# Sharing the input of an attention stage over four engines, moving its operands from SBUF to SBUF, and filling TensorE's waits with constant products

## The diff under test

- The row statistics are taken by VectorE alone with `bn_stats` and `bn_aggr`; the Square passes of ScalarE go. Blocks 1 to 3 are normalised by GpSimd.
- Of the three parts of q and k, the first and second are written by ScalarE, the remainder by VectorE, the third by GpSimd. VectorE makes the second and the third part of the last block. The values leave PSUM by ScalarE, and GpSimd adds their bias in SBUF.
- `kx` and `qx` go. The stacks are filled from the parts in SBUF, for one head and one part at a time (15 transfers a head), by SyncE, and for head 1 by ScalarE. The later groups of four heads are issued after heads 1 and 2 and no longer after heads 2 and 6. The rotary tables are made from head 8 on (before: from head 4), since they overwrite the parts.
- TensorE multiplies a constant of ones, 128x128 by 128x512 in bf16, 14 times ahead of the first turn, and twice ahead of each maximum piece of the lead from the third on. Nothing uses the products.

```diff
-TABLES_FROM = 4
-STACKS_AFTER = {2: 2, 6: 3}
+TABLES_FROM = 8
+STACKS_AFTER = {1: 2, 2: 3}
+V_BANK = (5, 6, 4, 5)
+DENSE_FIRST = 14
...
+        def stack_part_k(eng, u, b, j):
+
+            rows = parts_k[b][u::H1, j].unsqueeze(1).to_broadcast([D1, 3, CB])
+            eng.dma_start(kst[24 * j:24 * j + 24, u // PER_GROUP, NB - 1 - b, u % PER_GROUP], rows).then_inc(
+                stack_late[stack_of(u)] if b < 2 or u >= PER_GROUP else stack_early[u], 16)
+
+        def stack_q(eng, u):
+
+            for j in range(3):
+                eng.dma_start(qst[24 * j:24 * j + 24, u // PER_GROUP, u % PER_GROUP], parts_q[u::H1]).then_inc(
+                    stack_late[stack_of(u)], 16)
...
SyncE:
-            write_k(0)
-            sp.wait_ge(q_parts_out, 48)
-            stack_q(0)
-            for b in range(NB):
-                if b + 1 < NB:
-                    write_k(b + 1)
-                sp.wait_ge(k_parts_out[b], 16)
-                stack_k(0, b)
+            first_stack_k(0)
+            sp.wait_ge(q_first_ready, 1)
+            sp.wait_ge(q_mid_ready, 1)
+            sp.wait_ge(q_low_ready, 1)
+            stack_q(sp, 0)
+            for b in range(1, NB):
+                first_stack_k(b)
+
+            def stacks(first, last):
+                for u in range(first, last):
+                    stack_q(sp, u)
+                    for b in range(NB):
+                        stack_k(u, b)
+
+            stacks(2, 2 * PER_GROUP)
...
GpSimd:
+            normalised_input(1)
+            normalised_input(2)
+            normalised_input(3)
+            low_part_k(0)
+            low_part_q()
+            low_part_k(1)
+            low_part_k(2)
             gp.dma_start(trik, a["c_tri_k"]).then_inc(tri_in, 16)
+            gp.wait_ge(b_v_in, 16)
+            for b in range(NB):
+                values_with_bias(b)
...
                 if u == TABLES_FROM - 1:
-                    gp.wait_ge(q_parts_out, 48)
-                    for b in range(NB):
-                        gp.wait_ge(k_parts_out[b], 16)
+                    for v in list(range(PER_GROUP)) + list(range(PER_GROUP, H1, PER_GROUP)):
+                        gp.wait_ge(stack_late[stack_of(v)], 16 * in_stack(v))
...
ScalarE:
-                for j in range(4):
-                    act.activation(zsq[:, j], x[:, 4 * n + j, :], ACT.Square, bias=stat[:, 1, 4 * n + j:4 * n + j + 1],
-                                   accum_out=stat[:, 3, 4 * n + j:4 * n + j + 1]).then_inc(x_square, 1)
...
+                act.activation(parts_k[b][:, 1], raw_k[:, b % 2], ACT.Copy).then_inc(k_mid_ready, 1)
...
TensorE:
+            def dense(to):
+                return mm(bank[:, to, :], dense_in[:, 0:P], dense_in, start=True, stop=True)
...
+            pe.wait_ge(dense_ready, 1)
+            for _ in range(DENSE_FIRST):
+                last = dense(7)
+            last.then_inc(dense_done, 1)
+            turn_input(0)
...
-            for item in order:
+            for n, item in enumerate(order):
                 what, g, *i = item
+                if what == "max" and n < LEAD + len(pieces()) and n >= 2:
+                    dense(6)
+                    dense(6)
...
VectorE:
-            def split(raw, parts, ready, before):
-
-                step(ve.tensor_tensor(raw, raw, parts[0], ALU.subtract))
-                ve.tensor_copy(parts[1], raw).then_inc(ready, 1)
-                ve.wait_ge(ready, before + 1)
-                ve.tensor_tensor(parts[2], raw, parts[1], ALU.subtract).then_inc(ready, 1)
...
+                for t in range(4 * n, 4 * n + 4):
+                    ve.bn_stats(stats[:, t], x[:, t, :]).then_inc(x_stats, 1)
+                ve.wait_ge(x_stats, 4 * b + 4)
+                for t in range(4 * n, 4 * n + 4):
+                    ve.bn_aggr(spread[:, t], stats[:, t]).then_inc(x_mean, 1)
...
+                ve.scalar_tensor_tensor(out=raw_k[:, b % 2], in0=bank[:, 2 + b % 2, :], scalar=b_qk[:, 1:2], in1=parts_k[b][:, 0],
+                                        op0=ALU.add, op1=ALU.subtract).then_inc(k_raw_read, 1)
```

More of the change, by code:

```diff
@@ L277, in build @@
         raw_q = table_room[:, 0:TQ]
-        parts_q = [table_room[:, TQ + TQ // 2 * i:TQ + TQ // 2 * (i + 1)].bitcast(BF16) for i in range(3)]
+        parts_q = table_room[:, TQ:TQ + 3 * TQ // 2].bitcast(BF16).rearrange("p (i t) -> p i t", i=3)
         parts_k = [table_room[:, 3 * TQ + 3 * CB // 2 * b:3 * TQ + 3 * CB // 2 * (b + 1)].bitcast(BF16).rearrange("p (j t) -> p j t", j=3)
@@ L316, in build @@
         triq = part(P, dt=BF16)
-        osum = part(H1, NQ, D1 + 1)
+        osum_room = part(H1 * NQ * (D1 + 1))
+        osum = osum_room.rearrange("p (h t d) -> p h t d", h=H1, t=NQ)
+        stats = osum_room[:, 0:6 * NT].rearrange("p (t s) -> p t s", s=6)
+        spread = osum_room[:, 6 * NT:8 * NT].rearrange("p (t s) -> p t s", s=2)
+        dense_in = osum_room[:, 8 * NT:8 * NT + TQ // 2].bitcast(BF16)
         rden = part(H1 * NQ)
@@ L376, in build @@
         k_norm = sem("k_norm")
-        k_parts_out = [sem(f"k_parts_out_{i}") for i in range(NB)]
-        k_parts_ready = sem("k_parts_ready")
+        k_mid_ready = sem("k_mid_ready")
+        k_low_ready = sem("k_low_ready")
+        k_last_mid = sem("k_last_mid")
+        k_last_low = sem("k_last_low")
         k_passed = sem("k_passed")
@@ L397, in build @@
         one_ready = sem("one_ready")
+        ones_ready = sem("ones_ready")
+        dense_ready = sem("dense_ready")
+        dense_done = sem("dense_done")
         p_share = sem("p_share")
@@ L412, in build @@
         q_norm = sem("q_norm")
-        q_parts_out = sem("q_parts_out")
-        q_parts_ready = sem("q_parts_ready")
+        q_mid_ready = sem("q_mid_ready")
+        q_low_ready = sem("q_low_ready")
         q_proj = sem("q_proj")
@@ L437, in build @@
         small_ready = sem("small_ready")
-        stack_early = [sem(f"stack_early_{i}") for i in range(GROUPS)]
-        stack_late = [sem(f"stack_late_{i}") for i in range(GROUPS)]
+        stack_early = [sem(f"stack_early_{i}") for i in range(PER_GROUP)]
+        stack_late = [sem(f"stack_late_{i}") for i in range(PER_GROUP + GROUPS - 1)]
         table_ready = sem("table_ready")
@@ L442, in build @@
         v_copied = sem("v_copied")
+        v_first_read = sem("v_first_read")
         v_passed = sem("v_passed")
@@ L473, in build @@
         x_rstd = sem("x_rstd")
-        x_square = sem("x_square")
+        x_stats = sem("x_stats")
+        xn_shared = sem("xn_shared")
         xc_read = sem("xc_read")
@@ L525, in biases, with stack_of, in_stack @@
                 eng.dma_start(b2[:, :], a["L0_ffn_b2"].rearrange("l c -> c l")).then_inc(bias_in, 16)
+        def stack_of(u):
+            return u if u < PER_GROUP else PER_GROUP + u // PER_GROUP - 1
+        def in_stack(u):
+            return 9 if u < PER_GROUP else 15 * PER_GROUP
+        def stack_part_k(eng, u, b, j):
[6 more added lines that the diff above has]
+                    stack_late[stack_of(u)], 16)
         def wait(eng, what, value):
@@ L564, in _ @@
                              a["x_rows"][CB * n:CB * n + CB].rearrange("(t p) c -> p t c", p=P)).then_inc(x_in[b], 16)
[L565 to L575, removed]
@@ L603, in stacks, with stack_k, first_stack_k @@
-            def stacks(g):
-                stack_q(g)
-                for b in range(NB):
-                    stack_k(g, b)
-            stacks(1)
+            def stack_k(u, b):
+                for j in range(3):
+                    stack_part_k(sp, u, b, j)
+            def first_stack_k(b):
+                sp.wait_ge(k_first_ready, b + 1)
+                stack_part_k(sp, 0, b, 0)
+                sp.wait_ge(k_mid_ready if b < NB - 1 else k_last_mid, b + 1 if b < NB - 1 else 1)
+                stack_part_k(sp, 0, b, 1)
+                sp.wait_ge(k_low_ready if b < NB - 1 else k_last_low, b + 1 if b < NB - 1 else 1)
+                stack_part_k(sp, 0, b, 2)
@@ L613, in _ @@
                 if u in STACKS_AFTER:
-                    stacks(STACKS_AFTER[u])
+                    stacks(PER_GROUP * STACKS_AFTER[u], PER_GROUP * (STACKS_AFTER[u] + 1))
                 load, l = loads[u - 1]
@@ L676, in stack_rows, with normalised_input, low_part_k, values_with_bias @@
                 gp.dma_start(qst[ROWS:MASKED, g].rearrange("p h t -> p (h t)"), a["c_ones"]).then_inc(rows_in[g], 16)
+            gp.memset(one[:, :], 1.0).then_inc(one_ready, 1)
+            stack_rows(0)
+            gp.dma_start(triq, a["c_tri_q"]).then_inc(tri_in, 16)
             gp.dma_start(b_vo[:, 0, :], a["b_in_v"].partition_broadcast(P)).then_inc(b_v_in, 16)
-            gp.dma_start(triq, a["c_tri_q"]).then_inc(tri_in, 16)
-            stack_rows(0)
+            def normalised_input(b):
+                n = NB - 1 - b
+                gp.wait_ge(x_rstd, b + 1)
+                wait(gp, xnT_ready, b - 1)
+                for j in range(4):
+                    t = 4 * n + j
```

(192 more changed lines are left out.)

17 lines of the change are left out of this document (4 added, 13 removed).

## The program it belongs to

```python
def _L0_attn_ref(x, Wq, bq, Wk, bk, Wv, bv, Wo, bo):      # 2048 rows of 128, 16 heads of width 8
    q, k, v = split_heads(x @ Wq + bq), split_heads(x @ Wk + bk), split_heads(x @ Wv + bv)
    att = einsum('bhqd,bhkd->bhqk', q, k) / sqrt(8)
    att = softmax(where(tril, att, -inf))
    return merge(einsum('bhqk,bhkd->bhqd', att, v)) @ Wo + bo

x = x + _layernorm(_L0_attn_ref(_layernorm(x), ...))      # stage 1: what the change touches
x = x + _layernorm(_L0_ffn_ref(_layernorm(x), ...))       # stage 2: six layers of windowed attention and FFN
```

## Where the time went without the edit

| | |
|---|---|
| time, median of 3 runs | 684.02 us |
| profiled execution, slowest core (core 4) | 682.6 us |
| spans of the 8 cores | 672.3 to 682.6 us |
| TensorE products, busy | 582.4 us (85%) |
| VectorE, busy | 494.4 us (72%) |
| ScalarE, busy | 425.7 us (62%) |
| GpSimd, busy | 241.4 us (35%) |
| mean granted TensorE clock of core 4 | 0.923 |

### Its profile

One profiled execution on the slowest core, in us unless ns is written; L12 is line 12 of the kernel. 1 busy time (PEld: TensorE's weight loads), 2 busy tenths in 40 slices (PEclk: granted clock), 3 DMA queues, 4 the chain that ended last, 5 costly groups with the idle time before them and its releaser, 6 DMA issues. The chain is left out here.

```text
span 682.6 us, 18268 instructions; the slowest of 8 cores (672.3 to 682.6 us)
## 1 busy us (share of the span) xinstructions
PE 582.4 (85%) x7375; PEld 331.7 (49%) x7395; DVE 494.4 (72%) x673; ACT 425.7 (62%) x909; POOL 241.4 (35%) x280
## 2 busy tenths in 40 slices
PE   3669999999999872689999998879999999989873
PEld 2412333434334231236666666646666666665562
DVE  4667577777777416587888876798888888888733
ACT  6303467676666760247777777767777777777553
POOL 4018265445341400243334432444244334334410
PEclk9655699999999995689999999999999999999987
DMA  5754061222110000011123211331133133110110
GB/s 122 182 131 108 16 140 32 79 73 63 32 33 2 1 1 0 0 32 33 33 55 106 69 30 32 114 86 34 33 118 86 33 115 93 30 34 10 33 34 9
DMA packets 30672, 38.67 MB, mean 57 GB/s; under 512 B 7134, under 2 KB 20860, under 8 KB 30588
## 3 DMA queue, kind: packets, MB, share of 16 engines
q1 hardware_dynamic: 26892, 35.40, 19.4%
q0 software_dynamic: 3120, 1.83, 1.9%
q10 hardware_dynamic: 576, 0.26, 0.1%
HBM read 24.70 MB, written 2.88 MB: 40 GB/s over the span
## 5 line engine op out<-in xcount | busy, mean ns | idle before, releaser
L850 ACT ACTIVATE arena<-bank 128x464 f32<-128x464 f32 (+3 forms) x256 | 121.7, 527 | 87.9 <-PE bank L1024 60.5
L1340 DVE TENSOR_REDUCE arena<-bank 128x1 f32<-128x1024 f32 (+3 forms) x128 | 138.2, 1120 | 41.0 <-PE bank L1007 27.8
L748 POOL TENSOR_TENSOR arena<-arena 128x1024 f32<-128x1024 f32 x41 | 96.7, 2358 | 96.1 <-DVE arena L1430 95.8
L1005 PE MATMUL bank<-arena 73*128 73x512 bf16 (+3 forms) x256 | 80.6, 402 | 13.6 <-DVE arena L1340 6.7
L1093 PE MATMUL bank<-wqk,arena 128*128 128x512 f32 x164 | 85.3, 647 | 3.9 <-issue 3.7
L1024 PE MATMUL bank<-arena 76*128 76x464 bf16 (+3 forms) x256 | 81.3, 363 | 1.5 <-ACT arena L850 1.5
L762 POOL TENSOR_TENSOR arena<-arena 128x1024 f32<-128x1024 f32 x20 | 38.1, 1906 | 118.1 <-DVE arena L1455 118.1
L1133 PE MATMUL bank<-ident,arena 128*128 128x128 f32 (+2 forms) x488 | 62.9, 272 | 17.2 <-DVE arena L1441 10.9
L1133 PEld LDWEIGHTS bank<-ident,arena 128*128 128x128 f32 (+2 forms) x488 | 50.8, 144 | 39.7 <-DVE arena L1441 24.9
L1441 DVE TENSOR_TENSOR arena<-arena 128x1024 f32<-128x1024 f32 x41 | 50.1, 1221 | 23.6 <-ACT arena L869 13.9
L1040 PE MATMUL bank<-arena 128*9 128x464 f32 (+3 forms) x512 | 64.6, 546 | 0.4 <-ACT arena L850 0.4
(11 more groups left out here) (159 smaller groups left out, 950.5 us busy)
## 6 DMA issues: line engine op xcount, KB each, us to landing
arena<-arena SPq DMA_DIRECT2D x150, 64.0 KB, 2.0
wqk<-in_L_ffn_Wqkv SPq DMA_DIRECT2D x12, 512.0 KB, 4.1
arena<-kx SPq DMA_DIRECT2D x48, 96.0 KB
wv<-in_L_ffn_Wqkv SPq DMA_DIRECT2D x6, 512.0 KB, 5.4
wo<-in_L_ffn_Wo SPq DMA_DIRECT2D x24, 128.0 KB, 3.0
w<-in_L_ffn_W SPq DMA_DIRECT2D x6, 341.0 KB, 3.0
kx<-table_room SPq DMA_DIRECT2D x4, 384.0 KB, 3.6
qx<-table_room SPq DMA_DIRECT2D x3, 384.0 KB, 3.7
```

The source lines that it names most:

```text
L748: gp.tensor_tensor(qkr[:, s], qkr[:, s], rots[:, s], ALU.add).then_inc(done, 1)
L850: act.activation(ring[:, n % 8, lo:TQ], bank[:, 4 + n % 3, lo:TQ], ACT.Exp, scale=SCALE1).then_inc(exp_done, 1)
L1005: last = mm(bank[:, b, 0:n], qst[0:MASKED, g, h, P * t:P * t + P], kst[0:MASKED, g, 2 * c + j, h, 0:n], start=True, stop=True)
L1340: ve.tensor_reduce(pmax[:, u % 2, t, c:c + 1], src, AX.X, ALU.max).then_inc(piece_read, 1)
```

## A guess before measuring

The first 80 us were taken to be set by head 0's stacks, the lead of maximum pieces and TensorE's clock. 7 us from the clock and likeliest 8 from the lead, 15 off 684, gave 669 us, range 660 to 678.

## On the chip

The kernel now needs 5.8% more time.

The change makes the kernel slower: 724.74 us (719.47 to 726.96) against 684.42 us (682.14 to 688.32), four runs of each. The ratio is 1.0576, with an interval of 1.0520 to 1.0631. The profiled execution took 725.1 us on core 2. Times and ratios here leave out executions in a slower state of the chip; with them the medians of two kernels further down, the one with both edits to the waits and the same one without the constant products, are 684.05 and 683.17 us.

The account below looks back on a forecast made before the run.

Parts of the forecast that it names:

- two gains: In the first 80 us: 7 us from TensorE's clock and 3 to 12 us, likeliest 8, from the earlier lead.
- An earlier lead: The 17 maximum pieces ahead of the first exponential start about 25 us and end 12 us sooner at full clock.
- the 15 us of the sum: Total gain in the first 80 us: 7 us from the clock plus likeliest 8 us from the earlier lead.
- its 3 to 12 us: Gain from the earlier lead, likeliest 8 us; wholly at half clock the lead would end near 55 us.
- The clock: From 60 to 80 us: a TensorE kept busy from 25 us should win back 7 us lost at about half clock.
- the stacks of heads 4 to 7: Stack transfers on SyncE: only the whole train was timed, ending near 137 us; these heads got no wait of their own.
- one issue: One stack transfer issued on SyncE: 0.53 us, so some 210 issues take 111 us.
- strongest way to the other side: GpSimd's wait for all stacks before the tables: at 0.7 us an issue, a 35 us stall; slower by over 1%: 0.05.

## Looking back

### Why the prediction was wrong

The main cause of the slowdown is that the 240 small transfers which fill the stacks are nearly all issued by one engine, one every 0.637 us, and that two waits ask for more of that train than the work behind them needs. SyncE needs 9.55 us for the 15 transfers of a head and has issued the last of its 225 at 164.8 us. TensorE's first piece of head 4 waits for the stacks of heads 4 to 7 together and stalls for 20.8 us at 68 us. GpSimd waits for the stacks of all heads before it splits the maxima of head 8, which stalls TensorE for 20.5 us at 163.8 us. TensorE's clock falls to 0.50 around each stall. With both waits moved, and the tables that hang on the second one made later, the kernel took 679.72 us instead of 724.74 us. Every transfer, issue and constant product was still in it.

- **Forecast 669 us, measured 724.74 us, on the other side.** The sum held two gains and no term for the train of issues. What it left out costs some 45 us: that is what moving the two waits gives back.
- **An earlier lead: right.** It was put at 25 us, with the first exponential at 44 to 45 us at full clock. Measured were 26.35 us and 45.32 us, against 33.49 and 56.91 us before; the wait of 4.02 us between the first four pieces and the next is gone. At the 32nd exponential the cores are 13.2 us ahead in the mean, near the 15 us of the sum. One figure beside it does not come out: 14 of the 17 pieces of the lead carry constant products (the last has none), and wholly at half clock 14 pieces at 2.17 us and 3 at 1.09 us are 33.6 us and end it near 59 us, not 55, so the low end of its 3 to 12 us should have been a small loss.
- **The clock: right on most cores up to the stalls.** From 40 to 60 us core 2 has 1.00 and had 0.50 before. The 7 us that the forecast gave the clock were read from core 4 alone, the slowest: from 60 to 80 us the clock of the kernel before is between 0.52 (core 4) and 0.99 (core 7). It is the constant products that raise it. With the waits moved, it is 1.00 from 40 to 60 us on six of eight cores with the products, and 0.50 to 0.70 on all without them. The gain did not reach the end: the kernel then takes 0.9935 of the time before with the products and 0.9957 without, and the intervals overlap.
- **The step that failed: the stacks of heads 4 to 7.** The forecast asked when the whole train ends, but not when each group of stacks is complete, and put that wait at nothing. In the changed kernel heads from 4 on add to one semaphore for four heads, 60 transfers. SyncE starts with head 2 at 28.6 us. At 15 issues a head and the forecast's own 0.53 us an issue, heads 2 to 7 would be issued by 28.6 + 47.7 = 76 us, 8 us after TensorE wants head 4 at 68 us. The stall was there even at that price; at the real one it was 20.8 us.
- **The mis-sized term: one issue.** 0.53 us was taken from issues of 96 KB; issues of 24 KB came every 0.637 us. The forecast named the second stall as its strongest way to the other side: GpSimd waits for all stacks, 704 us at 0.7 us an issue. That was the right mechanism, but it was held for unlikely, and it was only one of two stalls. At 0.53 us its train of 210 issues ended near 137 us, just when head 8's maxima are due; at 0.637 us it would have ended near 160 us, and it ended at 164.8 us. The due moment was near right: without the first stall TensorE wants these maxima at 139.4 us. Behind the train's end GpSimd then had its bias transfers and the split still to do, so that TensorE went on only at 184.25 us.
- **The stalls are not separate costs.** With heads waited for one by one alone, the kernel took 720.71 us: the first stall vanished and the second grew to 45.5 us, because the train ends at 165 us either way. With GpSimd's wait alone moved behind head 11 it took 700.23 us, and the first stall stayed (21.6 us).
- **How much of the forecast gain can be had.** With both waits moved and eight of the weight loads put between the stacks, so that they do not come in one burst behind them, the kernel took 675.73 us, a ratio of 0.9890. In the mean of the cores the last exponential is then 13.8 us sooner than before the change; 4.6 us of that are lost in the next stage, for a reason that stays open.

The Trainium skill (DMA: Bandwidth & Descriptors, section "Issuing engines are not separate DMA queues") says that issuing from several engines saves only the time that a sequencer takes to initiate a DMA, and that this is "usually small relative to the DMA itself". Here that time is what binds: each transfer keeps SyncE busy for 0.637 us, and the wait ends 1.3 us after the last of them is issued. With head 2's transfers issued by ScalarE instead, the bytes and waits unchanged, the first stall shrank from 20.8 to 12.9 us and the kernel took 710.94 us, in a single run.

### What to carry to other kernels

Before a transfer is split into smaller ones, write the train of issues down as a resource: the number of issues times the time of one, from the engine's first to its last, and beside it the moment at which each waiter needs its part. A semaphore shared by several buffers makes the first of them wait for the last, and a wait for the whole train belongs right ahead of the first operation that needs all of it, which should come as late as it can. Where one stall is removed and another on the same train remains, the other grows by about as much; here 20.8 us went and 25.0 us came. The two have to be moved together.

### What the runs showed of the hardware

- What an issue costs does not grow with the bytes. From the trace after, by line: durations in ns (least, median, most), first and last start in us.

```profile
L547 SPq DMA_DIRECT2D arena<-table_room x180: 594/595/801, 12.9 to 164.2; - x180
L547 ACTq DMA_DIRECT2D arena<-table_room x12: 694/730/747, 25.2 to 33.6; - x12
```

  SyncE takes 0.595 us for 24 KB and 0.44 us for the 512 KB of a weight load (issued at 164.88 us). The two also differ in shape, and what the shape costs was not measured apart. ScalarE takes 0.73 us for the same 24 KB.
- A hole of 20 us in TensorE's work costs more than the hole. On core 2 the granted clock is 0.57 over the first and 0.58 in the 8 us behind it. Behind the second TensorE works again from 184.25 us on, nearly without a pause, and has 0.50 until 210 us. The Trainium skill (TensorE: Matmul & The Clock Gate, section Part 1: The HAM clock gate) says that the throttled state is the default and that activity releases it. Both stalls agree in that the clock is at its lower level behind a hole and comes back with work, here after as much as 26 us of it.
- Products that nothing reads can hold the clock at 1.00 from 40 to 60 us, where VectorE sets the pace of the lead. With both waits moved they did so on six of eight cores; the other two had 0.67 and 0.69. They made the lead no longer: the first exponential comes at 43.9 to 46.5 us with them and at 45.8 to 47.0 us without.
